# Output weights, first rows and turned outputs loaded in the last turns of attention; first output projection ahead of attention's last outputs

### Which function is being tuned?

```python
# x: (4, 4096, 1024)
# attention: H = 8 heads, DK = DV = 128
q = l2norm(x @ Wq); k = l2norm(x @ Wk); v = x @ Wv; alpha = sigmoid(x @ Wg)
def step(S, qkva):                       # for each token, each head
    S = a_t[..., None] * S + k_t[..., None] * v_t[:, :, None, :]
    o_t = einsum('bhkv,bhk->bhv', S, q_t)
x = layernorm(x + o @ Wo)
# FFN: F = 4096; weights quantised to -1, 0, 1 by the mean of |w|
def bitlinear(x, w, b):                  # rmsnorm, 8-bit rows, ternary weights
    return einsum('bsd,fd->bsf', act_quant(rmsnorm(x)), weight_quant(w)) + b
h = gelu(bitlinear(x, w1, b1)); y = bitlinear(h, w2, b2)
out = layernorm(x + y)
```

### What was edited?

The held pieces 32 to 39 are loaded one by one, each when its own block of the ternary buffer has been read, instead of all eight when the sixteenth has. The output weights are loaded in two parts, two turns and one turn earlier than the one load before. The turned outputs of tiles 0 and 1 get a buffer in the attention weights' place, and with their rows they are loaded in the last two turns. The biases are loaded by GpSimd's queue, in five parts, each when its staging slot is free. On PE the projection of tile 0 goes ahead of the last unit's outputs, into banks 0 and 1, and the projections of tiles 1 and 2 go ahead of the FFN; on DVE tile 0's eviction goes ahead of the last scaling and clips, and tile 1's normalisation ahead of the FFN's evictions.

```diff
--- before.py
+++ after.py
@@ -76,7 +76,8 @@
         ld_w = [sem("ld_w0"), sem("ld_w1")]
         ld_st = [sem(f"ld_st{i}") for i in range(6)]
         ld_hold = [sem(f"ld_hold{i}") for i in range(16)]
-        ld_wo, ld_b1, ld_b2 = sem("ld_wo"), sem("ld_b1"), sem("ld_b2")
+        ld_wo, ld_b2 = sem("ld_wo"), sem("ld_b2")
+        ld_b1 = [sem(f"ld_b1{i}") for i in range(4)]
         ld_o = [sem("ld_o0"), sem("ld_o1")]
         ld_xt = [sem("ld_xt0"), sem("ld_xt1")]
 
@@ -150,7 +151,7 @@
         WVf = tern[:, 49152:65536].bitcast(BF16)
 
         WO = [xT[:, h * 1024:(h + 1) * 1024] for h in range(8)]
-        OTL = [xT[:, k * 1024:(k + 1) * 1024] for k in (8, 9)]
+        OTL = [wts[:, 2048:3072], wts[:, 5120:6144]]
         N1T = [xT[:, k * 1024:(k + 1) * 1024] for k in (10, 11)]
         N1S, JO = [xT[:, k * 1024:(k + 1) * 1024] for k in (12, 13)]
         HID, N2TM, JH = vt[:, 0:8192].bitcast(F32), vt[:, 8192:12288], vt[:, 16384:18432]
@@ -302,6 +303,8 @@
                     sp.dma_start(out=buf, in_=w2c[:, i - 32, :]).then_inc(done, 16)
 
             def load_o(t):
+                m = NQ - NSG + t // 4
+                sp.wait_ge(st_o[m % 2], 16 * (m // 2 + 1))
                 sp.dma_start_transpose(out=OTL[t % 2].rearrange("p (h n) -> p h n", h=8),
                                        in_=d_o[t * 128:(t + 1) * 128, :]).then_inc(ld_o[t % 2], 16)
 
@@ -344,30 +347,31 @@
             for i in range(12, 16):
                 load_hold(i)
             for u in range(NU):
+                if u == NU - 2:
+                    sp.wait_ge(gate_mm, NU - UH)
+                    sp.wait_ge(key_mm, NU - UH)
+                    load_x(0)
+                    sp.wait_ge(qry_mm, NQ - NSG)
+                    load_o(0)
                 if u >= 1 and has_q(u - 1):
                     store_o(u - 1)
-                if u and TERNS[u - 1] < 16 <= TERNS[u]:
-                    sp.wait_ge(t_rd, 16)
-                    for i in range(32, 40):
-                        load_hold(i)
+                if u == NU - 1:
+                    sp.wait_ge(gate_mm, NU)
+                    sp.wait_ge(key_mm, NU)
+                    load_x(1)
+                    sp.wait_ge(qry_mm, NQ)
+                    load_o(1)
+                for b in range(8, 16):
+                    if u and TERNS[u - 1] <= b < TERNS[u]:
+                        sp.wait_ge(t_rd, b + 1)
+                        load_hold(24 + b)
                 for _ in range(sum(i not in HELD for i in mean_pieces(u)) + len(tern_pieces(u))):
                     if k < len(ORDER_L):
                         load_piece(k)
                         k += 1
 
-            sp.wait_ge(t_ok, 64)
-            sp.dma_start(out=B1B, in_=db1[:]).then_inc(ld_b1, 16)
-            sp.dma_start(out=B2, in_=db2[:]).then_inc(ld_b2, 16)
-            sp.wait_ge(gate_mm, NU)
-            sp.wait_ge(key_mm, NU)
-            sp.wait_ge(qry_mm, NQ)
-            sp.wait_ge(st_o[0], 8 * NQ - 16)
-            sp.wait_ge(st_o[1], 8 * NQ - 16)
-            load_x(0)
-            load_x(1)
-            load_o(0)
-            load_o(1)
             store_o(NU - 1)
+
             def refill(t):
                 sp.wait_ge(a_mm, t - 1)
                 load_o(t)
@@ -375,8 +379,8 @@
                 load_x(t)
 
             refill(2)
+            turn1(0)
             refill(3)
-            turn1(0)
             for t in range(-1, PT):
                 if t + 2 < PT:
                     turn1(t + 2)
@@ -479,16 +483,29 @@
                 h, s = divmod(u, UH)
                 if u >= 0 and s == NSG and h + 2 < H8:
                     load_w(h + 2)
-                if u == NU - 3:
-                    pool.wait_ge(gate_mm, NU - 2)
-                    pool.wait_ge(key_mm, NU - 2)
-                    pool.wait_ge(qry_mm, NQ - 2)
-                    pool.dma_start(out=xT[:, 0:8192].rearrange("p (h n) -> p h n", h=8),
-                                   in_=dwo.rearrange("(h p) n -> p h n", p=128)).then_inc(ld_wo, 16)
-
+                if u == NU - UH:
+                    pool.wait_ge(gate_mm, u + 2)
+                    pool.wait_ge(key_mm, u + 2)
+                    pool.wait_ge(qry_mm, qn(u + 1) + 1)
+                    pool.dma_start(out=xT[:, 0:6144].rearrange("p (h n) -> p h n", h=6),
+                                   in_=dwo[0:768, :].rearrange("(h p) n -> p h n", p=128)).then_inc(ld_wo, 16)
+                if u == NU - UH + 1:
+                    pool.wait_ge(gate_mm, u + 2)
+                    pool.wait_ge(key_mm, u + 2)
+                    pool.wait_ge(qry_mm, qn(u + 1) + 1)
+                    pool.dma_start(out=xT[:, 6144:8192].rearrange("p (h n) -> p h n", h=2),
+                                   in_=dwo[768:1024, :].rearrange("(h p) n -> p h n", p=128)).then_inc(ld_wo, 16)
+
+            last_use = [max(j for j in range(k, len(ORDER_L), 6)) for k in range(5)]
+            for k in range(4):
+                pool.wait_ge(t_ok, ORDER_L[last_use[k]][1] + 1)
+                pool.dma_start(out=B1B[:, k * 1024:(k + 1) * 1024], in_=db1[:, k * 1024:(k + 1) * 1024]
+                               ).then_inc(ld_b1[k], 16)
+            pool.wait_ge(t_ok, ORDER_L[last_use[4]][1] + 1)
+            pool.dma_start(out=B2, in_=db2[:]).then_inc(ld_b2, 16)
             pool.wait_ge(ld_b2, 16)
             for t in range(PT):
-                pool.wait_ge(a_ok, 3 * t + 3)
+                pool.wait_ge(a_q, t + 1)
                 pool.tensor_tensor(YT[t % 4], YT[t % 4], B2, ALU.add).then_inc(a_yb)
 
         @blk.tensor
@@ -608,6 +625,16 @@
                     mm = pe.matmul(ps_o[:, ps_], QD[m % 2][:, ps_], TS[:, ps_], start=False, stop=True,
                                    skip_group_check=True)
                 mm.then_inc(o_mm)
+
+            def out_proj(t):
+                pe.wait_ge(ld_o[t % 2], 16 * (t // 2 + 1))
+                if t >= 2:
+                    pe.wait_ge(a_ev, 2 * t)
+                for half in range(2):
+                    for h8 in range(8):
+                        mm = pe.matmul(ps[(4 if t else 0) + half][:, 0:512], OTL[t % 2][:, h8 * 128:(h8 + 1) * 128],
+                                       WO[h8][:, half * 512:half * 512 + 512], start=(h8 == 0), stop=(h8 == 7))
+                mm.then_inc(a_mm)
 
             pe.wait_ge(ld_const, 48)
             pe.wait_ge(cst_ok, 7)
@@ -644,16 +671,6 @@
                     pe.matmul(ps_m, c_onef[:], wmp[:, 64 + wi:65 + wi], start=True, stop=True,
                               skip_group_check=True).then_inc(m_bc)
 
-            def out_proj(t):
-                pe.wait_ge(ld_o[t % 2], 16 * (t // 2 + 1))
-                if t:
-                    pe.wait_ge(a_ev, 2 * t)
-                for half in range(2):
-                    for h8 in range(8):
-                        mm = pe.matmul(ps[4 + half][:, 0:512], OTL[t % 2][:, h8 * 128:(h8 + 1) * 128],
-                                       WO[h8][:, half * 512:half * 512 + 512], start=(h8 == 0), stop=(h8 == 7))
-                mm.then_inc(a_mm)
-
             def ffn1(t, s):
                 if s == 0:
                     pe.wait_ge(a_cp[t % 2], 16 * (t // 2 + 1))
@@ -676,32 +693,36 @@
                     mm.then_inc(f_mm2)
 
 
-            outs(NU - 1)
-            pe.wait_ge(ld_wo, 16)
-            pe.wait_ge(sc_mask, NQ)
-            pe.wait_ge(st_add, H8 * NTA)
-            out_proj(0)
+            pe.wait_ge(ld_wo, 32)
             pe.wait_ge(gate_exp, NU)
             pe.wait_ge(key_sq, NU)
             pe.wait_ge(key_dec, NU)
-            pe.wait_ge(key_tt, NU)
+            out_proj(0)
+            outs(NU - 1)
+            pe.wait_ge(sc_mask, NQ)
+            pe.wait_ge(st_add, H8 * NTA)
+            out_proj(1)
+            out_proj(2)
+            pe.wait_ge(a_ev, 2)
             pe.wait_ge(nrm_cl, NU + 1)
             pe.wait_ge(qry_sq, NQ)
             pe.wait_ge(qry_dec, NQ)
+            pe.wait_ge(key_tt, NU)
             pe.wait_ge(o_ev, NQ)
-            pe.wait_ge(t_ok, 64)
-            out_proj(1)
+            pe.wait_ge(t_ok, 32)
             for t in range(-1, PT):
                 if t + 1 < PT:
                     for s in range(4):
                         ffn1(t + 1, s)
-                if t + 3 < PT:
+                if 3 <= t + 3 < PT:
                     out_proj(t + 3)
                 if t + 1 < PT:
                     for s in range(4, 8):
                         ffn1(t + 1, s)
                 if t >= 1:
                     pe.wait_ge(f_ev2, 2 * t)
+                if t == 0:
+                    pe.wait_ge(t_ok, 64)
                 if t >= 0:
                     for bb in range(4):
                         ffn2(t, bb)
@@ -1059,11 +1080,6 @@
                 for i in mean_pieces(u):
                     if i in MEAN_V:
                         mean_v(i)
-            out_scale(NU - 1)
-            for i in tern_pieces(NU - 1)[1:]:
-                clip(i)
-
-
             def zcol(t, k):
```

(28 more changed lines are left out.)

### What does the profiler show before the change?

How to read it: one execution, slowest core, us unless ns; L and a number is a source line. 1 busy time by engine, 2 the same in 40 slices (tenths; PEclk the granted TensorE clock), 3 DMA queues, 4 the chain that set the end, 5 groups by cost and what they waited for, 6 DMA issues and landing times.

```text
span 951.4 us, 16612 instructions; the slowest of 8 cores (945.9 to 951.4 us)
## 1 busy us (share of the span) xinstructions
PE 826.9 (87%) x4692; PEld 393.1 (41%) x4692; DVE 699.5 (74%) x1327; ACT 497.3 (52%) x838; POOL 178.9 (19%) x228
## 2 busy tenths in 40 slices
PE   2999888888688878336799999999999999999995
PEld 0444544444344444212344444444444444444442
DVE  0026888788598777514889888898889888988882
ACT  0336868888478888312355353535353434444351
POOL 3001445444243443301000000000000000000000
PEclk9999999999899989767999999999999999999999
DMA  8999866566963766861324343344435342433132
GB/s 138 169 259 289 262 162 140 154 137 193 288 158 80 166 201 212 161 188 38 78 56 89 78 100 67 89 87 91 80 76 105 74 103 54 78 67 78 34 76 80
DMA packets 144168, 119.76 MB, mean 126 GB/s; under 512 B 121296, under 2 KB 121424, under 8 KB 143184
## 3 DMA queue, kind: packets, MB, share of 16 engines
q1 hardware_dynamic: 138576, 103.50, 42.1%
q0 software_dynamic: 5504, 15.21, 10.5%
HBM read 96.14 MB, written 12.58 MB: 114 GB/s over the span
## 4 chain that ended last, share of the span: by engine, by line
PE 67%; ACT 8%; issue 8%; DVE 8%; DMA 7%; DVEq 1%; ACTq 0%; POOL 0%; SPq 0%; POOLq 0%
PE pt L672 23%; PE ps L663 23%; PE ps L653 6%; PE ps L518 3%; PE ps L506 3%; PE pt L506 3%; DMA xT<-od 2%; DMA xT<-xdm 2%; PE ps L528 2%; PE ps L539 2%; DVE work L987 2%; ACT stg L804 1%; DVE tern L1022 1%; ACT work L768 1%; DMA tern<-w2t 1%
## 5 line engine op out<-in xcount | busy, mean ns | idle before, releaser
L663 PE MATMUL ps<-tern,xT 128*128 128x512 fp8e4 x1024 | 231.6, 385 | 18.2 <-DMA xT<-xT 11.5
L663 PEld LDWEIGHTS ps<-tern,xT 128*128 128x128 bf16 x1024 | 101.3, 99 | 144.1 <-issue 27.4
L492 POOL TENSOR_TENSOR work<-work,stg 128x1024 f32<-128x1024 f32 x16 | 38.0, 2374 | 452.9 <-DVE work L1113 452.9
L672 PE MATMUL pt<-tern,vt 128*128 128x512 fp8e4 x512 | 111.8, 379 | 0.0
L1131 DVE SCALAR_TENSOR_TENSOR vt<-ps,scp,stg 128x512 f32<-128x512 f32 x128 | 89.7, 740 | 19.2 <-PE ps L663 19.0
L857 ACT ACTIVATE vt<-vt 128x1024 f32<-128x1024 f32 x64 | 66.0, 1053 | 31.7 <-DVE vt L1131 31.5
L1137 DVE TENSOR_REDUCE sct<-vt 128x1 f32<-128x1024 f32 x64 | 77.4, 1211 | 1.2 <-ACT vt L857 1.2
L653 PE MATMUL ps<-xT 128*128 128x512 bf16 x256 | 59.6, 387 | 21.4 <-DMA xT<-od 19.8
L935 DVE TENSOR_TENSOR_SCAN work<-below,work 128x520 f32<-128x520 f32 (+1 forms) x40 | 45.3, 1131 | 44.3 <-ACT work L726 37.6
L843 ACT ACTIVATE wts<-work 128x1024 f32<-128x1024 f32 x16 | 16.9, 1057 | 114.1 <-DVE work L1078 114.1
L1003 DVE TENSOR_REDUCE wmp<-tern 128x1 f32<-128x1024 f32 x24 | 28.0, 1209 | 64.0 <-DMA tern<-w1t 54.6
(11 more groups left out here) (129 smaller groups left out, 1341.3 us busy)
## 6 DMA issues: line engine op xcount, KB each, us to landing
stg<-w2t SPq DMA_DIRECT2D x48, 512.0 KB, 5.3
stg<-w1t SPq DMA_DIRECT2D x32, 512.0 KB, 7.2
tern<-w1t SPq DMA_DIRECT2D x16, 512.0 KB, 16.2
wts<-xtm SPq DMA_DIRECT2D x16, 512.0 KB, 4.1
xT<-xdm POOLq DMA_DIRECT2D x4, 1024.0 KB, 33.6
od<-work SPq DMA_DIRECT2D x32, 128.0 KB, 4.7
tern<-w2t SPq DMA_DIRECT2D x8, 512.0 KB, 14.2
out<-work SPq DMA_DIRECT2D x8, 512.0 KB, 2.9
```

Source lines behind the costliest of these rows:

```text
L663: mm = pe.matmul(ps[s % 4][:, 0:512], N1T[t % 2][:, c * 128:(c + 1) * 128], tern[:, c * 4096 + s * 512:c * 4096 + (s + 1) * 512], start=(c ...
L672: mm = pe.matmul(ps_z[half], N2F[t % 2][bb][:, c2 % 8 * 128:(c2 % 8 + 1) * 128], tern[:, 32768 + c2 * 1024 + half * 512:32768 + c2 * 1024 ...
```

### How fast was the old version?

| | before |
|---|---|
| median of 3 runs | 953.5 us (953.01 to 954.63) |
| profiled execution's own time | 952.97 us |
| its span (slowest core, 6) | 951.4 us |
| PE busy | 826.9 us (87%) |
| DVE busy | 699.5 us (74%) |
| ACT busy | 497.3 us (52%) |
| POOL busy | 178.9 us (19%) |
| moved by DMA | 119.76 MB |

### Did it help?

New time over old: 0.9633, so faster.

| | before | after |
|---|---|---|
| median | 953.9 us (953.0 to 954.6) | 917.8 us (916.7 to 923.1) |
| ratio | | 0.9633 (95%: 0.9594 to 0.9672) |
| span of the profiled slowest core | 951.4 us (core 6) | 916.5 us (core 4) |
| PE busy | 826.9 us (87%) | 827.3 us (90%) |
| DVE busy | 699.5 us (74%) | 671.6 us (73%) |

A forecast was written before the change was run, and what follows sets the result against it. The prediction took waits for loads, in attention and at the seam, as the bound to relieve. Its terms, 8 + 23.5 + 4 - 1 = 34.5 us off 953.9 us, gave 919 us, 80% between 912 and 929.

The forecast's parts named there:

- the two places: Waits for loads in attention (held pieces, 8 us) and at the seam between attention and the FFN (FFN 23.5 us earlier).
- The burst of eight held pieces: In attention: DVE's 9.35 us wait for eight weight pieces loaded at once nearly all goes, 8 us.
- The turned outputs stand in the queue behind the biases: At the seam: the first projection waits 20.17 us because 2.5 MB of biases and the first rows are queued ahead.
- Outputs, rows and weights lie ready when the last turn ends: At the seam: turned outputs lie ready, so projection 0 (3.6 us), outputs (about 1) and projection 1 (3.6) end near 400.7.
- The biases start behind the last clips and share with the turn, 2 us: At the seam: biases share DMA engines with tile 1's turn and tile 2's outputs, costing 2 us before the FFN.
- the forecast 414 us for the FFN: Start of the first FFN product: 412 us plus 2 us for the biases' sharing, instead of 437.46.
- the forecast 23.5: At the seam: the FFN starts 23.5 us earlier.
- The last turns pay about 1 us: End of attention: the last turns lose about 1 us by sharing their DMA engines with the earlier loads.
- Filling gets 4 us shorter: Pipeline filling: tile 1's normalisation and projection 2 moved ahead of the FFN win 4 of its 7 us.
- The way to the other side: Projection 2 waits about 17 us behind biases; transposes stall SyncE and state updates some 20 more: 957 us; slower, chance 0.02.

### Why was the prediction right in its sum, and where its steps were wrong?

The forecast was 919 us (912 to 929), and the kernel took 917.8, from 953.9. The direction, the two places, and the sum held. Two steps of the mechanism did not, two sizes were off in opposite ways, and two parts that the runs and traces show to matter were not in the sum at all. That the sum came so close is partly luck.

**The main cause.** Before, attention ended with some 5.5 MB of plain loads in or still to come to the DMA engines: 2 MB of output weights, issued at 384.90 us and landing 19.3 us later, 1 MB of rows and 2.5 MB of biases, with the transposed outputs behind. For 18 us the engines computed nothing while the DMA engines moved 275 GB/s. The change starts the weights two turns and one turn earlier (358.29 and 367.34 us), starts the first rows and turned outputs in the last turns, and takes the wait for the last store off the first eviction: from the last score mask to the first FFN product it is 24.7 us instead of 46.8, so 22.1 of the 37.6 us that the stages add up to. With the weights' load alone put back in its old place the kernel lost 14.1 us again, with the old order of the engines and the wait for the store 9.0, with rows and outputs loaded late 7.2. In the stage itself they cost 15.1, 6.9 and 4.8 us. These sum to more than its 22.1 us, so the parts overlap: with the weights late, for instance, the second tile's transpose was held 8.72 us at its issue too. No single one is the whole, and none of the three was tried alone in the kernel before.

**The burst of eight held pieces: right.** Before, eight loads (4 MB) went out at once when the last of their blocks was free, and DVE waited 9.35 us for them; I counted 8. Loading the pieces one by one alone, in the kernel before, made it 0.9903 of the time (9.3 us). In the changed kernel the stretch gets 8.9 us shorter and the next one 1.2 us longer.

**"The turned outputs stand in the queue behind the biases": wrong as the reason.** The row showed a wait for the transposes, and I named what stood ahead of them in their queue. With the biases moved behind them and nothing else, in the kernel before, projection 0 came 7.3 us earlier but still waited 12.3 us for its turned outputs; the first eviction then waited for the last store, which now stood behind the biases, and the kernel took 0.9984 of the time, 1.5 us less. With the biases put back into the same queue in the changed kernel it took 0.9619 against 0.9633, no difference. Most of the transposes' time came from the other bytes in flight: two of them kept SyncE 14.11 us though no bias stood ahead. The Trainium skill has a rule on this in "Trainium Kernel Development and Optimization", Key Constraints: the transfers of all issuing engines run on the same 16 DMA engines and interleave, and spreading them saves only issue time. The run that moved the biases from GpSimd's queue to SyncE's agrees with it. The output weights' earlier load, the dearest part by these runs (14.1 us), had no term of its own in my sum.

**"Outputs, rows and weights lie ready when the last turn ends": nearly.** The first output projection (projection 0) waited 1.21 us on core 6 for its turned outputs, and ran for 5.09 us, not 3.6, partly at a granted clock of 1.2 GHz. Their load waits for the store of these outputs to land, 12.03 us on core 6. The weights' load makes it so long: the transpose left 12.1 to 13.5 us behind the store's issue on the eight cores, and 3.9 to 4.5 us behind it with the weights loaded late.

**"The biases start behind the last clips and share with the turn, 2 us": wrong in its time, and the share was larger.** They left at 387.31 us, inside the last turn, one us behind projection 0's start. Projection 2 waited 7.24 us for tile 2's outputs beside them, then ran for 5.69 us, partly at a granted clock of 1.2 GHz (the warm one took 3.6), right in front of the FFN. The forecast 414 us for the FFN did not yet count the 8 us won in attention, so it means 406 here, and the FFN began at 408. From the last mask it was 22.1 us earlier, near the forecast 23.5.

**"The last turns pay about 1 us": too small.** They pay 2.5 us (15.6 to 18.1, the time from the 30th to the last score mask), and with the output weights loaded late again 0.9 us: 1.6 of the 2.5 us are the price of the weights' earlier load. ACT then waits for FFN pieces; on core 6 by 0.77 and 1.97 us.

**"Filling gets 4 us shorter": mis-sized, it was 11.1, and 4.3 of them came from a part that I did not count.** From the first FFN product to the third tile's first eviction it took 54.2 us instead of 65.3. With projection 2 and tile 1's normalisation put back behind the first FFN products it took 60.8, so their order is 6.6 of the 11.1 us, of which 1.8 are paid back by a later FFN start. In time that order was worth 3.8 us, by itself within the uncertainty.

Some 2.5 of these 6.6 us go with the granted clock. Before, PE had stood for 20 us and was then 8.97 us busy in 22; the FFN's first 32 products took 9.71 us, at 0.50 (1.2 GHz) for the first 5 us and at 1.00 (2.4 GHz) from 444 us on. With the order put back they took 9.37 us. In the changed kernel the slow stretch falls on projection 2, and they took 7.1 us. With the weights loaded late the same products started slow again (9.2 to 10.0 us on all eight cores, everything else in filling as changed), and filling took 56.7 us, 2.5 more. The start of the FFN, granted clock third from the end, before:

```profile
437.00:440.00 3.00, 2.54 (x7) 0.93 (x8) 0.00 (x0) 0.00 (x0) 0.00 (x0) 0.50 0.00 0
```

and after:

```profile
408.00:421.00 13.00, 13.00 (x62) 5.84 (x60) 9.89 (x17) 7.37 (x8) 2.35 (x1) 1.00 0.20 41
```

The other 4.5 us are not the clock, as the first products were nearly as slow with the order put back (9.37 us) as before (9.71). They lie on DVE, and 4.3 of them come from one wait that the diff changes and the account of the change does not name: GpSimd adds the second bias when the last instruction of DVE's normalisation is done (`a_q`), and no longer when the one before it is (`a_ok`). Before, this addition and that last instruction started together, core 6:

```profile
452.32 2.34 POOL L492 TENSOR_TENSOR work<-work,stg 128x1024 f32<-128x1024 f32 x1 [15.96 <-DVE work L1113]
452.35 2.86 DVE L1117 TENSOR_SCALAR xT<-work 128x1024 bf16<-128x1024 f32 x1 [0.17 <-DVE work L1113]
```

After, the same two for the third tile:

```profile
442.17 0.69 DVE L1133 TENSOR_SCALAR xT<-work 128x1024 bf16<-128x1024 f32 x1 [0.17 <-DVE work L1129]
...
443.00 2.35 POOL L509 TENSOR_TENSOR work<-work,stg 128x1024 f32<-128x1024 f32 x1 [30.50 <-DVE xT L1133]
```

DVE's instruction takes 2.86 us in 15 of the 16 tiles before and 0.69 in all 16 after, on every core; that is 32.6 us of DVE's work, which in all is 27.9 us less. Two of them stand between the first FFN product and the third tile's first eviction, 4.3 us together. From there on the saving does not show in the time (448.3 and 449.1 us to the end). No run changed this wait alone, so the 4.3 us are read from the traces.

The misses cancelled: 7.1 us more from filling and 0.9 more from the burst, against 1.5 us more lost in the last turns, 1.4 less at the seam, 1.2 lost behind the burst and 0.8 to the end. By stages the change is 37.6 us, by the medians 36.1.

**The way to the other side** (projection 2 held up behind the biases, the transposes stalling SyncE and the state updates, 957 us) came in small: a store that took 12.03 us to land did hold SyncE in the last turns, and projection 2 did wait 7.24 us, but no 20 us were lost in attention. With that early wait taken out again (rows and outputs loaded late) the last two turns were no shorter, 18.4 us.

### What carries over to other kernels?

Where compute stands still and the DMA engines are full, count the bytes that are in flight or due there, whatever their queue, and move the largest one whose buffer is free into a stretch where the engines have room; reordering the queue only moved the wait here. Then look at what each engine waits for in its own order: a wait for a store's landing ahead of the first eviction, with the last outputs ahead of the first projection, cost 9.0 us here; and a prefetch that waits for a buffer should go piece by piece as each part comes free; one burst after the last part cost 9.3 us. And compare an instruction's mean time before and after, not only the waits: a step of DVE's normalisation went from 2.86 to 0.69 us because another engine's work moved off it.

### What did the runs show of the hardware that was not expected?

A transposing load can hold its issuing engine. With the DMA engines full, the first one held SyncE for 14.61 us in the kernel before and one held it for 8.72 us with the output weights loaded late; two held it for 14.11 us with the biases behind them. In the changed kernel those of the first two tiles took 1.33 and 1.23 us to issue, and the third, beside the biases, 3.67.

A store of 128 KB that lands in a median of 4.8 us took 12.03 us beside the output weights.

An idle stretch is paid after it ends too: before, the first 32 FFN products ran 9.71 us, starting at a granted clock of 0.50, behind a stretch of 20 us without a product and 22 us in which PE was 8.97 us busy; in the changed kernel they took 7.1.

An elementwise instruction of DVE and one of GpSimd, both on 128x1024 in SBUF, held each other up. When GpSimd's addition began 0.03 us ahead, DVE's instruction took 2.86 us instead of 0.69. In the first tile DVE's began 0.03 us ahead: it took 0.69 us, and the addition 2.85 instead of 2.34.
